# Whole w1 for the first expert pair, and four w2 loads held instead of three

**Trace summary.** The page is one execution under the profiler, slowest core; times in us unless marked ns, Lnnn a source line. Parts: engine busy times, 40 slices in busy tenths (PEclk is TensorE's granted clock), DMA queues, the critical chain, the costliest instruction groups (busy, mean ns, idle before and its releaser), DMA issues.

```text
span 62.4 us, 1164 instructions
## 1 busy us (share of the span) xinstructions
PE 50.6 (81%) x376; PEld 30.3 (49%) x376; DVE 35.3 (57%) x158; ACT 27.7 (44%) x46; POOL 20.0 (32%) x59
## 2 busy tenths in 40 slices
PE   3978999998556689998499999999999999990000
PEld 1314456554222424433296689966886576560000
DVE  3379998993677876799899239570410052144000
ACT  0499847954455888073033005830499820000000
POOL 6799993900001440066788200000000000003810
PEclk9999999999999755569999999999999999999755
DMA  0399999999999996005589718999999998000210
GB/s 0 85 359 257 341 366 366 343 351 351 331 347 349 350 353 220 20 5 118 152 294 284 276 43 203 380 295 357 358 348 373 386 387 287 1 0 0 88 60 10
DMA packets 13545, 14.82 MB, mean 237 GB/s; under 512 B 648, under 2 KB 13040, under 8 KB 13536
## 3 DMA queue, kind: packets, MB, share of 16 engines
q1 hardware_dynamic: 12608, 12.62, 62.3%
q0 software_dynamic: 816, 2.01, 10.3%
q10 hardware_dynamic: 112, 0.07, 0.6%
HBM read 13.08 MB, written 2.36 MB: 247 GB/s over the span
## 4 chain that ended last, share of the span: by engine, by line
PE 59%; DMA 12%; DVE 9%; issue 6%; ACT 4%; POOL 3%; ACTq 1%; POOLq 0%; DVEq 0%
PE bank L703 23%; PE bank L687 12%; DMA w_got<-in_L_ffn_w_dram,w_index 7%; DMA router_rows<-in_L_ffn_router_w_dram 5%; PE bank L532 4%; PE bank L546 4%; POOL out_dram L520 3%; PE bank L551 3%; PE bank L543 3%; PE bank L562 2%; PE bank L719 2%; ACTq L790 1%; DVE floors L956 1%; PE bank L720 1%; ACT limit L860 1%
## 5 line engine op out<-in xcount | busy, mean ns | idle before, releaser
L703 PE MATMUL bank<-w_sb,spare_sb 128*64 128x256 f32 x128 | 14.7, 382 | 0.0
L532 PE MATMUL bank<-ones_b 128*128 128x512 bf16 x37 | 13.4, 486 | 1.1 <-POOL ones_b L420 1.1
L703 PEld LDWEIGHTS bank<-w_sb,spare_sb 128*64 128x64 f32 x128 | 8.8, 137 | 4.5
L520 POOL DMA_INDIRECT out_dram<-floors,out_index x2 | 2.0, 1020 | 22.7 <-DVE floors L1158 22.4
L687 PE MATMUL bank<-ev_pair,w_got 128*128 128x128 f32 x64 | 7.8, 278 | 0.8 <-DMA w_got<-in_L_ffn_w_dram,w_index 0.8
L846 ACT ACTIVATE spare_sb<-bank 128x512 f32<-128x512 f32 x8 | 4.6, 593 | 8.6 <-PE bank L687 8.6
L687 PEld LDWEIGHTS bank<-ev_pair,w_got 128*128 128x128 f32 x64 | 7.4, 192 | 1.3 <-DMA w_got<-in_L_ffn_w_dram,w_index 1.3
L1065 DVE TENSOR_SCALAR rate<-bank,pair_gate 128x256 f32<-128x256 f32 x4 | 1.9, 484 | 9.5 <-PE bank L703 9.5
L501 POOL DMA_INDIRECT w_got<-in_L_ffn_w_dram,w_index x4 | 4.1, 1026 | 5.5 <-DVE w_index L1054 4.9
L532 PEld LDWEIGHTS bank<-ones_b 128*128 128x128 bf16 x37 | 3.4, 111 | 4.4 <-issue 2.4
L947 DVE SCALAR_TENSOR_TENSOR x_lo<-x_sb,x_hi 128x512 fp32r<-128x512 f32 x8 | 5.4, 686 | 0.1
(11 more groups left out here) (217 smaller groups left out, 77.8 us busy)
## 6 DMA issues: line engine op xcount, KB each, us to landing
w_sb<-in_L_ffn_w_dram SPq DMA_DIRECT2D x8, 1024.0 KB, 10.9
x_sb<-in_x_dram SPq DMA_DIRECT2D x8, 256.0 KB, 4.8
out_dram<-x_sb SPq DMA_DIRECT2D x1, 2048.0 KB, 13.9
cond<-in_cond_dram ACTq DMA_DIRECT2D x2, 32.0 KB, 2.4
w_got<-in_L_ffn_w_dram,w_index POOLq DMA_INDIRECT x4, 5.0
cond<-in_cond_dram SPq DMA_DIRECT2D x1, 32.0 KB, 2.0
x_rows<-in_x_dram,out_index POOLq DMA_INDIRECT x2, 3.5
out_dram<-floors,out_index POOLq DMA_INDIRECT x2, 3.0
```

The source lines that it names most:

```text
L520: g.indirect_dma_start(out=out_rows[:, :], out_offset=bass.IndirectOffsetOnAxis(ap=out_index[:, t:t + 1], axis=0), in_=ffn_out[:, t, :], i ...
L532: nc.tensor.matmul(bank[2][:, 0:4 * P], ones_b[:, :], ones_b[:, :].unsqueeze(1).to_broadcast([P, 4, P]), start=True, stop=True)
L703: mm = nc.tensor.matmul(Y[d % 2][at, :], hT[:, d % 2, f, at], w2_sb[:, 2 * d + side, f, :], start=(f == 0), stop=(f == FC - 1))
```

**Starting point.**

- median of 3 runs: 63.84 us
- the profiled execution: 64.18 us, span 62.4 us
- mean granted TensorE clock: 0.914
- PE, VectorE, ScalarE busy: 50.6, 35.3, 27.7 us
- moved by DMA: 14.82 MB, 237 GB/s over the span

**Task.**

```python
# x (32, 64, 256), cond (32, 256), router_w (8, 256), w1 (8, 256, 1024), w2 (8, 1024, 256)
c = cond[:, None, :] + cumsum(relu(x) * 0.001, axis=1)
spikes = diff of floor(c) along the 64 steps, divided by 0.001   # nearly all zero
probs = softmax(spikes @ router_w.T); top_v, top_i = top_k(probs, 2)
# each token goes to two experts, as long as they have room
out = x + sum over its experts of gate * (gelu(token @ w1[e]) @ w2[e])
```

**Change tried.** Pair 0 no longer gathers. All of w1 of experts 0 and 1 is loaded plainly (2 MB, after x, before w2). The spikes themselves are placed into lanes by a gate-free map (`place_steps`), copied out by ScalarE, and `whole_hidden` multiplies all 256 channels, in two halves of 128, for one expert's 64 lanes at a time. It is called in four quarters with the maps of pairs 1 to 3 between them; the `keep_warm` calls there are gone. Four w2 loads go ahead of the wait for gathers, which are now three; four follow. The remaining diff renumbers the gathered pairs.

```diff
-    WARM = (3, 3, 3, 3)
+    FIRST_W2 = 4
+    HELD_FOR = 3
+        w1_whole = [[w1_got[:, 0, :], rate[:, 2:RING, :, :].rearrange("p r a c -> p (r a c)")],
+                    [spare_w1[:, k, :] for k in range(KC)]]
...
+            for e in range(2):
+                for k in range(KC):
+                    sp.dma_start(w1_whole[e][k], w1[e, k * P:(k + 1) * P, :]).then_inc(w1_whole_in[e], 16)
             for e in range(E):
-                if e == E - 3:
-                    for d in range(D):
+                if e == FIRST_W2:
+                    for d in range(HELD_FOR):
                         sp.wait_ge(w1_in[d], 16)
...
-            for d in range(D):
+            for d in range(1, D):
                 gather(d)
...
+            def place_steps():
+                pe.wait_ge(lead_paired, 2)
+                for k in range(KC):
+                    for t in range(ST):
+                        mm = nc.tensor.matmul(pair_steps_ps[:, k, :], spikes[:, t, k * P:(k + 1) * P],
+                                              pair_map[:, t, 0:2, :].rearrange("p e n -> p (e n)"),
+                                              start=(t == 0), stop=(t == ST - 1))
+                mm.then_inc(pair_steps_mm, 1)
+            def whole_hidden(half, side):
+                pe.wait_ge(w1_whole_in[side], 16 * KC)
+                pe.wait_ge(pair_steps_set, 1)
+                for i in range(CH):
+                    f = half * CH + i
+                    for k in range(KC):
+                        mm = nc.tensor.matmul(HID[0][half][:, i * PAIRS + side * HALF:i * PAIRS + (side + 1) * HALF],
+                                              w1_whole[side][k][:, f * P:(f + 1) * P],
+                                              pair_steps[:, k, side * HALF:(side + 1) * HALF],
+                                              start=(k == 0), stop=(k == KC - 1))
+                if side:
+                    mm.then_inc(h_ready, 1)
...
-            for d in range(D):
-                make_map(d)
-                keep_warm(WARM[d])
-            hidden(0)
+            place_steps()
+            whole_hidden(0, 0)
+            make_map(1)
+            whole_hidden(0, 1)
+            make_map(2)
+            whole_hidden(1, 0)
+            make_map(3)
+            whole_hidden(1, 1)
             project(0)
...
-            clear_got(1)
...
             clear_got(2)
+            act.wait_ge(pair_steps_mm, 1)
+            nc.scalar.copy(pair_steps[:, :, :], pair_steps_ps).then_inc(pair_steps_set, 1)
             clear_got(3)
...
+            dve.wait_ge(pairs_set, 1)
+            for e in range(2):
+                for t in range(ST):
+                    ins = v.tensor_scalar(pair_map[:, t, e, :], slot1[:, e * HALF:(e + 1) * HALF], ev_info[:, t, e, 2:3],
+                                          info[:, t, 1:2], ALU.is_equal, ALU.mult)
+                ins.then_inc(lead_paired, 1)
...
-            make_lanes(0)
-            make_lanes(1)
-            make_index(0)
             make_lanes(2)
             make_lanes(3)
...
-            pair_events(0)
...
-            for e in range(E):
+            for e in range(2, E):
```

More of the change, by code:

```diff
@@ L170, in adaln_ffn_kernel @@
         spare_theta = spare_sb[:, :, :].rearrange("p j c -> p (j c)")
-        ev_pair = sb("ev_pair", [P, D, PAIRS])
-        map_got = sb("map_got", [P, D, MI])
+        ev_pair = sb("ev_pair", [P, D - 1, PAIRS])
+        map_got = sb("map_got", [P, D - 1, MI])
+        pair_steps = sb("pair_steps", [P, KC, PAIRS])
         pair_map = sb("pair_map", [P, ST, E, HALF], BF16)
-        w1_index = sb("w1_index", [P, D], I32)
+        w1_index = sb("w1_index", [P, D - 1], I32)
         w1_got = sb("w1_got", [P, D, FFN])
@@ L179, in adaln_ffn_kernel @@
             "p (d f n) -> p d f n", d=2, f=FC)
+        spare_w1 = spare_theta[:, 2 * FC * PAIRS:2 * FC * PAIRS + KC * FFN].rearrange("p (k f) -> p k f", k=KC)
+        w1_whole = [[w1_got[:, 0, :], rate[:, 2:RING, :, :].rearrange("p r a c -> p (r a c)")],
+                    [spare_w1[:, k, :] for k in range(KC)]]
         y = rate[:, 0, :, :]
@@ L311, in adaln_ffn_kernel @@
         paired = sem("paired")
-        w1_in = [sem(f"w1_in{i}") for i in range(D)]
+        w1_whole_in = [sem(f"w1_whole_in{i}") for i in range(2)]
+        w1_in = [sem(f"w1_in{i}") for i in range(1, D)]
+        lead_paired = sem("lead_paired")
+        pair_steps_mm = sem("pair_steps_mm")
+        pair_steps_set = sem("pair_steps_set")
         h_ready = sem("h_ready")
@@ L364, in adaln_ffn_kernel @@
         verdict_ps = bank[6][0:1, 0:1]
-        MAP = [bank[i][:, 0:MI] for i in (0, 1, 6, 7)]
+        MAP = [bank[i][:, 0:MI] for i in (1, 6, 7)]
+        pair_steps_ps = bank[3][:, 0:KC * PAIRS].rearrange("p (k n) -> p k n", k=KC)
         OUT = [bank[t][:, 0:H] for t in range(ST)]
@@ L498, in gather @@
             def gather(d):
-                pool.wait_ge(cleared, d + 1)
-                pool.wait_ge(indexed, d + 1)
+                pool.wait_ge(cleared, d)
+                pool.wait_ge(indexed, d)
                 g.indirect_dma_start(
                     out=w1_got[:, d, :], out_offset=None, in_=w1_rows[:, :],
-                    in_offset=bass.IndirectOffsetOnAxis(ap=w1_index[:, d:d + 1], axis=0),
-                    bounds_check=E * H - 1, oob_is_err=False, compute_op=ALU.bypass).then_inc(w1_in[d], 16)
-            for d in range(D):
+                    in_offset=bass.IndirectOffsetOnAxis(ap=w1_index[:, d - 1:d], axis=0),
+                    bounds_check=E * H - 1, oob_is_err=False, compute_op=ALU.bypass).then_inc(w1_in[d - 1], 16)
+            for d in range(1, D):
                 gather(d)
@@ L655, in make_map @@
                 n = 0
-                if d == 0:
+                if d == 1:
                     pe.wait_ge(channels_set, 1)
@@ L659, in make_map @@
                 for e in (2 * d, 2 * d + 1):
-                    pe.wait_ge(maps_set, e + 1)
+                    pe.wait_ge(maps_set, e - 1)
                     for t in range(ST):
-                        mm = nc.tensor.matmul(MAP[d], ev_lane[:, t, e, :], ev_info[:, t, e, :],
+                        mm = nc.tensor.matmul(MAP[d - 1], ev_lane[:, t, e, :], ev_info[:, t, e, :],
                                               start=(n == 0), stop=(n == 2 * ST - 1))
@@ L668, in take_pairs @@
                 pe.wait_ge(info_set2, 1)
-                pe.wait_ge(pairs_mapped, E)
+                pe.wait_ge(pairs_mapped, E - 2)
                 for d in range(D):
@@ L676, in take_pairs @@
                 mm.then_inc(pair_mm, 1)
+            def place_steps():
[18 more added lines that the diff above has]
+                    mm.then_inc(h_ready, 1)
             def hidden(d):
-                pe.wait_ge(w1_in[d], 16)
-                pe.wait_ge(map_out, d + 1)
+                pe.wait_ge(w1_in[d - 1], 16)
+                pe.wait_ge(map_out, d)
                 for half in range(2):
@@ L687, in hidden @@
                         mm = nc.tensor.matmul(HID[d % 2][half][:, i * PAIRS:(i + 1) * PAIRS],
-                                              w1_got[:, d, f * P:(f + 1) * P], ev_pair[:, d, :], start=True, stop=True)
+                                              w1_got[:, d, f * P:(f + 1) * P], ev_pair[:, d - 1, :], start=True, stop=True)
                     mm.then_inc(h_ready, 1)
             def project(d):
-                pe.wait_ge(map_out, D)
+                pe.wait_ge(map_out, D - 1)
                 if d >= 2:
@@ L796, in _ @@
             act.wait_ge(warm_set, 2)
-            clear_got(0)
+            clear_got(1)
             act.wait_ge(masks, 5)
@@ L1051, in make_index @@
             def make_index(d):
-                dve.wait_ge(mapped, d + 1)
-                link(v.tensor_copy(map_got[:, d, :], MAP[d]))
-                v.scalar_tensor_tensor(w1_index[:, d:d + 1], map_got[:, d, 0:1], 2 * d * H - 1 + FAR, map_got[:, d, 1:2],
+                dve.wait_ge(mapped, d)
+                link(v.tensor_copy(map_got[:, d - 1, :], MAP[d - 1]))
+                v.scalar_tensor_tensor(w1_index[:, d - 1:d], map_got[:, d - 1, 0:1], 2 * d * H - 1 + FAR, map_got[:, d - 1, 1:2],
                                        ALU.add, ALU.add).then_inc(indexed, 1)
             def pair_events(d):
-                v.tensor_scalar(ev_pair[:, d, :], slot1[:, 0:PAIRS], map_got[:, d, 2:3], None, ALU.is_equal).then_inc(map_out, 1)
+                v.tensor_scalar(ev_pair[:, d - 1, :], slot1[:, 0:PAIRS], map_got[:, d - 1, 2:3], None, ALU.is_equal).then_inc(map_out, 1)
             def take_y(d):
```

**Outcome.** Slower: a run takes 14.8% more time than it did.

The kernel went from 64.04 us (63.57 to 64.81, 10 runs) to 73.68 us (72.98 to 74.56, 10 runs): ratio 1.148, 95% interval 1.143 to 1.153. It is slower by 9.6 us, far outside the forecast range. Every ratio here leaves out the profiled executions and, of the rest, slow runs, more than 1.5% above the fastest of their kernel.

The account below looks back on a forecast made before the run. The prediction took the copy of x to the output, delayed by later gathers and 3 us of extra held loads to 56.8 to 58.8, as the bound before the scatter, cancelling any early TensorE gain: 64.9 us, range 63.3 to 66.7.

Parts of the forecast that it names:

- the side: Whole kernel: slower, 64.9 us; slower by over 1% 0.60, within 1% 0.21, faster by over 1% 0.19.
- The start: First pair's product with w1: starts near 25.9 instead of 30.79, no longer waiting for the first gather.
- The price of a record: Whole-channel product: 64 records, each half of the old 128 ns or as much, 4.1 to 8.2 us at full clock.
- The clock: Start of the whole-channel product: only its first two microseconds run at granted clock 0.50; product ends at 31.8 to 35.5.
- The loads: Held w2 loads behind the maps: last gather at 36.5 to 38.5, against 36.24; one megabyte more held, 3 us.
- this term, the second of the sum: Copy of x to the output: lands at 56.8 to 58.8 instead of 53.6, past the result's first half near 56.28.
- the rest of that argument: End of the load queue: besides the late copy of x, the last w2 pair may come late too; no size given.
- the copy, by which the forecast came to slower: Before the scatter: x's copy to the output, at 56.8 to 58.8, ends last, so fast early products gain nothing.

**Why the prediction was right about the side and wrong about the size.**

The main cause of the 9.6 us is TensorE's clock. The product with w1 that the change brings in, 64 records of 64 columns that each load a 128x128 f32 weight, ran from 26.24 to 40.68 at a granted clock of 0.50 (1.2 GHz), and so did most of the first project, the multiplication by w2 behind it. With eight wide matmuls (bf16, 512 columns, result unused) put ahead of the product, the same 64 records ran at 1.00 (2.4 GHz) in 7.5 us, maps included, against 14.44, and the first project in 3.6 instead of 5.95. The clock thus costs 6.94 + 2.35 = 9.3 us. The product's own greater work at full clock costs 7.5 - 2.05 = 5.45. The earlier start gives back 4.55. That is 10.2, the delay of the result between the two profiles (66.04 against 55.84).

The run with the wide matmuls closes the sum: its product began 2.2 us later and its last project waited 2.2 us for a w2 load, which leaves 9.3 - 4.4 = 4.9 us of gain; its result was added at 61.19, 4.85 us before that of the changed kernel. The sum also says what the change was worth without the clock: 5.45 - 4.55, a loss of about 0.9 us. That is an estimate, since no run had the clock up at 26.24.

Point by point:

- The start: the product was forecast to begin near 25.9 and began at 26.24. The wait for the first gather, to 30.79, did go away.
- The price of a record: between half of the old 128 ns and as much, 4.1 to 8.2 us for 64 at full clock. Measured: 7.35, with the maps moved ahead of the product. The number of columns does not set it: with 128 columns instead of 64 a record still took 213 ns at 0.50 and 112 at 1.00, so that the weight load is the likely limit. The Trainium skill's page "TensorE: Matmul & The Clock Gate", section "LDWEIGHTS (loading the stationary operand)", gives the time of a weight load as its columns divided by 1.2, in ns; an estimate from that for 128 columns is 107 ns. The trace is near it at full clock only (111 to 112 ns a record).
- The clock: the forecast let only the first two microseconds of the product run at the lower level, which costs about 1 us, and nothing behind them. This is the step that failed: the clock cost 9.3 us. The forecast took over from the kernel before that the clock comes back near 27.8, while the change took away twelve wide matmuls, six of which ran ahead of that return, and put narrow products there. So the product was to end at 31.8 to 35.5 and ended at 40.68. With the 7.5 us that it takes at full clock it would have ended at 33.7, inside that range; its start and its price per record were sized well. (The two ends leave 0.8 and 0.4 us for the three maps, which took 0.3.)
- The cause has two halves: what had raised the clock was gone, and what stood in its place did not raise it. Eight wide matmuls ahead of the product brought the clock back. In the kernel before, taking the twelve out cost 3.1 us by itself (ratio 1.048). With all twelve put back, three ahead of each quarter of the product, the clock stayed at 0.50 through the whole product, and the kernel took 77.2 us in its one run. With 128 columns a record and nothing else changed, in one run too, the clock rose about 6 us into the product. The Trainium skill's same page, section "Part 1: The HAM clock gate", says that the lower level is the default and that activity releases it; the trace agrees on the two levels, but TensorE counted as busy in every microsecond from 27 on while the clock stayed low to 45.
- The loads: the last of the gathers that hold back w2 was put at 36.5 to 38.5 and came at 43.3, since the maps stood behind the slow quarters. The copy of x to the output was to land at 56.8 to 58.8, past the first half of the result; it landed at 63.9, 2.6 us before it (66.04 + 0.44 = 66.5). So this term, the second of the sum, was not on the path, and it was not in any of the runs.
- Yet the rest of that argument, that late loads cost time, holds once the clock is up. With the wide matmuls ahead the kernel took 69.0 us at best (ratio 1.094), because the last project waited 2.2 us for its w2 load; the copy landed 0.4 us before the result. With three loads held instead of four it took 67.0 to 67.6; with the maps moved ahead of the product, 67.6 to 68.1. None came below the kernel before.

So the side came right in part by luck: the copy, by which the forecast came to slower, was never last, and what remained of its reasons is the greater work of the product, about 0.9 us. The size was missed by the clock. What the clock looks at stays open; nothing here settles it. A way to raise it without delaying the product was not tried.

**What to carry to other kernels.**

Before replacing or moving matmuls, read the granted clock just ahead of that place, and price the new ones at both levels: matmuls that look like padding may be what lets the next stage run at full clock. When each matmul loads new f32 weights for few columns, do not count on fewer columns to save time: here 64 and 128 took the same. And where a load waits for data that TensorE helps to make, a slower TensorE stage returns a second time as a late load, visible only when the first loss is mended.

**What the runs showed of the hardware.**

- Narrow f32 records (64 columns, 128x128 weights) kept the clock at 1.00 for 7.5 us when it was up, and did not raise it in 14.4 us when it was down, though TensorE was busy throughout.
- Twelve wide matmuls in four lots of 1.3 us, with 3.3 us of narrow records between, did not raise it within the product; eight ahead of it did, in a row or in three lots with only the short maps between.
- The rise is not tied to one moment of the program: with the same eight wide matmuls, begun at 25.4 and at 25.8, it came near 27.7 in one profile (69.0 us) and near 30.0 in another (68.2 us, with three loads held).
- A record of 64 columns and one of 128 took the same time, 213 ns at 0.50 and 111 to 112 ns at 1.00.
